# Second norm of the recurrence layer applied by ScalarE, and its feed-forward mix split between ScalarE and VectorE

## The diff under test

The class of the second norm becomes the one that ScalarE applies: VectorE also negates the mean, GpSimd also makes the product of the negated mean and the reciprocal deviation, and ScalarE does the four tiles as the first thing in `body(b)`. GpSimd takes the power of the second norm ahead of that of the first norm. After the copy to `xn2T` ScalarE multiplies it by `ffn_mix_k` into `now2`; VectorE adds `past_share` (1 - `ffn_mix_k`, made once) times the token before, in one operation in place of two. The small buffers for this move some addresses.

```diff
@@ -1696,7 +1696,6 @@
     k_bank, v_bank, r_bank, x1_bank = banks[7], banks[1], banks[6], banks[2]
     f_bank, kv_bank = (banks[4], banks[3]), banks[5]
     norm_x, xs, xnT = first.norm, first.xs, first.xnT
-    norm_1 = Norm(small, sem, "norm_1", minus_half, None)
     yn_done = sem("yn_done")
     norm_3 = NormOnAct(small, sem, "norm_3", minus_half, None, yn_done)
     tanh_r = sb("tanh_r", [C, TOK])
@@ -1706,6 +1705,7 @@
     numer = sb("numer", [C, 1 + TOK])
     denom = sb("denom", [C, 1 + TOK])
     minus_first = small("minus_first", [C, 1])
+    past_share = small("past_share", [C, 1])
     diff = sb("diff", [C, TOK])
     args = sb("args", [C, 4, TOK])
     exps = sb("exps", [C, 4, TOK])
@@ -1720,7 +1720,7 @@
     gated = sb("gated", [C, TOK])
     x1 = late("x1", [P, TILES, C])
     xhat2 = late("xhat2", [P, TILES, C])
-    step2 = late("step2", [C, TOK])
+    now2 = late("now2", [C, TOK])
     xk2 = late("xk2", [C, TOK])
     relu = late("relu", [P, 2, TOK])
     square = late("square", [P, FCH, TOK])
@@ -1748,6 +1748,7 @@
     x1_projected = sem("x1_projected")
     x1_done = sem("x1_done")
     xhat2_done = sem("xhat2_done")
+    norm_1 = NormOnAct(small, sem, "norm_1", minus_half, None, xhat2_done)
     x2T_moved = sem("x2T_moved")
     xn2T_done = sem("xn2T_done")
     mixed2 = sem("mixed2")
@@ -1797,10 +1798,10 @@
                 past(b + 1, 1)
             if b >= 2:
                 add(b - 2)
+            if after >= 1:
+                norm_1.take_power(pool, b + 1)
             if after >= 3:
                 norm_x.take_power(pool, b + 3)
-            if after >= 1:
-                norm_1.take_power(pool, b + 1)
             if after == 2:
                 r.norm.take_power(pool, 0)
             if after == 1:
@@ -1812,8 +1813,8 @@
         past(0, 1)
         before.last_power(pool)
         before.last_add(pool)
+        norm_1.take_power(pool, 0)
         norm_x.take_power(pool, 2)
-        norm_1.take_power(pool, 0)
         for b in range(SEQS):
             body(b)
         add(SEQS - 2)
@@ -1848,6 +1849,12 @@
             act.wait_ge(x2T_moved, b + 1)
             act.activation(xn2T[:, 1:1 + TOK], x1_bank[:, :], ACT.Identity, scale=w["g2"][:, :],
                            bias=w["b2"][:, :]).then_inc(xn2T_done, 1)
+
+        def mix_now(b):
+            act.wait_ge(xn2T_done, 2 * b + 1)
+            if b >= 1:
+                act.wait_ge(mixed2, b)
+            act.activation(now2[:, :], xn2T[:, 1:1 + TOK], ACT.Copy, scale=w["ffn_mix_k"][:, :]).then_inc(xn2T_done, 1)
 
         def squares(b):
             for f in range(FCH):
@@ -1873,11 +1880,13 @@
 
         def body(b):
             after = SEQS - 1 - b
+            norm_1.apply(act, b, lambda t: xhat2[:, t, :], lambda t: x1[:, t, :])
             if after >= 2:
                 first.apply_x(act, b + 2)
             if after == 1:
                 r.normalize(act, 0, first=True)
             move_x2T(b)
+            mix_now(b)
             if after >= 1:
                 distance(b + 1, 0)
                 distance(b + 1, 1)
@@ -1907,7 +1916,7 @@
         act.activation(exp_decay[:, :], w["decay"][:, :], ACT.Exp).then_inc(decay_done, 1)
         first.apply_x(act, 1)
         first.scale_xs(act, 1)
-        act.wait_ge(decay_done, 3)
+        act.wait_ge(decay_done, 4)
         distance(0, 0)
         distance(0, 1)
         for n in range(4):
@@ -1949,7 +1958,7 @@
             mm.then_inc(x2T_moved, 1)
 
         def project_gate(b):
-            pe.wait_ge(xn2T_done, b + 1)
+            pe.wait_ge(xn2T_done, 2 * b + 1)
             for t in range(TILES):
                 for n in range(2):
                     mm = pe.matmul(x1_bank[:, t * P:(t + 1) * P], xn2T[:, t * P + 1 - n:(t + 1) * P + 1 - n],
@@ -1957,7 +1966,7 @@
             mm.then_inc(gate_projected, 1)
 
         def ffn(b):
-            pe.wait_ge(mixed2, 2 * b + 2)
+            pe.wait_ge(mixed2, b + 1)
             if b == 0:
                 pe.wait_ge(before.yn_done, 4 * SEQS)
             for f in range(FCH + LAG):
@@ -2061,13 +2070,9 @@
                .then_inc(x1_done, 1)
 
         def mix2(b):
-            dve.wait_ge(xn2T_done, b + 1)
-            dve.tensor_tensor(step2[:, :], xn2T[:, 1:1 + TOK], xn2T[:, 0:TOK], ALU.subtract)\
-               .then_inc(mixed2, 1)
-            dve.wait_ge(mixed2, 2 * b + 1)
-
-            dve.scalar_tensor_tensor(out=xk2[:, :], in0=step2[:, :], scalar=w["ffn_mix_k"][:, :],
-                                     in1=xn2T[:, 0:TOK], op0=ALU.mult, op1=ALU.add).then_inc(mixed2, 1)
+            dve.wait_ge(xn2T_done, 2 * b + 2)
+            dve.scalar_tensor_tensor(out=xk2[:, :], in0=xn2T[:, 0:TOK], scalar=past_share[:, :], in1=now2[:, :],
+                                     op0=ALU.mult, op1=ALU.add).then_inc(mixed2, 1)
 
         def add_ffn(b):
             dve.wait_ge(kv_done, b + 1)
@@ -2094,7 +2099,6 @@
             after = SEQS - 1 - b
             if after >= 1:
                 scan_top(b + 1)
-            norm_1.apply(dve, b, lambda t: xhat2[:, t, :], lambda t: x1[:, t, :], xhat2_done)
             if after >= 1:
                 subtract_top(b + 1)
                 clip(b + 1, 0)
@@ -2128,10 +2132,11 @@
         dve.wait_ge(decay_done, 1)
         dve.tensor_scalar(decay[:, :], exp_decay[:, :], -1.0, None, ALU.mult).then_inc(decay_done, 1)
         dve.wait_ge(weights_loaded, weights_count)
+        dve.tensor_scalar(past_share[:, :], w["ffn_mix_k"][:, :], -1.0, 1.0, ALU.mult, ALU.add).then_inc(decay_done, 1)
         dve.tensor_scalar(minus_first[:, :], w["first"][:, :], -1.0, None, ALU.mult).then_inc(decay_done, 1)
         dve.wait_ge(first.rstd_2_done, 1)
         first.second_variance(dve, 1)
-        dve.wait_ge(decay_done, 2)
+        dve.wait_ge(decay_done, 3)
         scan_top(0)
         subtract_top(0)
         for n in range(2):
@@ -2271,7 +2276,7 @@
 
 
         free, end = -(-nc.sbuf_base // 32) * 32, nc.sbuf_usable_end // 32 * 32
-        middle, right = free + 62 * 1024, free + 103 * 1024
+        middle, right = free + 62 * 1024, free + 103 * 1024 + 256
         attention_area = Area(nc, free, end)
         sw_area = Area(nc, free, middle)
         kept_area = Area(nc, middle, right)
@@ -2287,8 +2292,8 @@
         low2 = {"w1": kept_area("low_w1", [C, E1 + 1, P], FP32R)[:, :, :]}
         weights2 = {"w1": w2["w1"][:, :, :]}
         high2_done, low2_done = sem("high2_done"), sem("low2_done")
-        rwkv_small_area = Area(nc, kept_area.at, kept_area.at + 640)
-        kept_area.at += 640
+        rwkv_small_area = Area(nc, kept_area.at, kept_area.at + 768)
+        kept_area.at += 768
         relu_area = Area(nc, kept_area.at, end)
         rwkv_front = RwkvFront(nc, kept_area, ctx, banks[0], x, added[1], ident, minus_half, w1, weights_1a,
                                weights_1a_count)
```

## The program it belongs to

```python
def _L1_attn_ref(x, ...):
    ...
    xn = layer_norm(x, ln1_g, ln1_b)
    xx = token_shift(xn)
    ...
    rwkv = sr * wkv(time_decay, time_first, k, v)
    x = x + jnp.einsum('btd,cd->btc', rwkv, Wo)
    xn2 = layer_norm(x, ln2_g, ln2_b)
    xx2 = token_shift(xn2)                      # the token before, 0 for the first
    xk2 = xn2 * ffn_mix_k + xx2 * (1.0 - ffn_mix_k)
    xr2 = xn2 * ffn_mix_r + xx2 * (1.0 - ffn_mix_r)
    kf = jnp.square(jax.nn.relu(jnp.einsum('btc,fc->btf', xk2, Wk_ffn)))
    kv = jnp.einsum('btf,cf->btc', kf, Wv_ffn)
    x = x + jax.nn.sigmoid(jnp.einsum('btc,dc->btd', xr2, Wr_ffn)) * kv
    return x
```

## Baseline

| | before |
|---|---|
| median of 3 runs | 858.96 us (857.57 to 859.21) |
| the profiled execution's own time | 857.16 us |
| its span | 855.4 us |
| mean granted TensorE clock | 0.932 |
| PE busy | 696.1 us (81%) |
| DVE busy | 676.6 us (79%) |
| ACT busy | 471.4 us (55%) |
| POOL busy | 462.7 us (54%) |
| 540 to 560 us: busy of PE, DVE, ACT, POOL | 17.83, 18.68, 13.01, 11.10 us of 20 |

### Profiler output for the unedited kernel

One profiled execution on the slowest core, in us unless ns is written; L12 is line 12 of the kernel. 1 busy time (PEld: TensorE's weight loads), 2 busy tenths in 40 slices (PEclk: granted clock), 3 DMA queues, 4 the chain that ended last, 5 costly groups with the idle time before them and its releaser, 6 DMA issues.

```text
span 855.4 us, 16093 instructions
## 1 busy us (share of the span) xinstructions
PE 696.1 (81%) x5728; PEld 518.6 (61%) x5728; DVE 676.6 (79%) x1802; ACT 471.4 (55%) x939; POOL 462.7 (54%) x487
## 2 busy tenths in 40 slices
PE   3676998898786778888857888887569999999994
PEld 1345776676565667776535555555357777877773
DVE  4466778786875697888788989988768998898974
ACT  4324455555455235434626666765356667877664
POOL 7334455555566356565654454553445566565554
PEclk9579899999999889999979999988789999999998
DMA  5416224742200112211100000000035335534450
GB/s 146 91 27 123 51 49 100 144 90 48 54 4 3 50 51 67 85 51 54 48 1 0 1 1 0 2 0 1 0 126 189 122 137 198 173 122 166 149 186 25
DMA packets 40640, 62.73 MB, mean 73 GB/s; under 512 B 7976, under 2 KB 32184, under 8 KB 37488
## 3 DMA queue, kind: packets, MB, share of 16 engines
q1 hardware_dynamic: 32816, 58.72, 23.9%
q10 hardware_dynamic: 7744, 2.99, 1.8%
HBM read 46.24 MB, written 2.47 MB: 57 GB/s over the span
## 4 chain that ended last, share of the span: by engine, by line
PE 29%; DVE 29%; POOL 14%; issue 12%; ACT 6%; DMA 5%; SPq 4%; POOLq 0%; ACTq 0%; DVEq 0%
PE bank L1465 5%; POOL re_weighed_low L1335 5%; DMA at_q_rows<-at_max_partsT 4%; PE bank L878 2%; DVE sw_gated L1176 2%; PE bank L879 2%; PE bank L880 2%; PE bank L480 2%; PE bank L511 2%; PE bank L485 2%; SPq L236 2%; PE bank L462 2%; DVE sw_hidden L1186 2%; PE bank L527 1%; DVE re_weighed_low L1331 1%
## 5 line engine op out<-in xcount | busy, mean ns | idle before, releaser
L279 POOL TENSOR_SCALAR_AFFINE_SELECT at_probs<-at_probs 128x512 f32<-128x512 f32 x128 | 81.0, 635 | 105.6 <-ACT at_probs L381 104.7
L619 DVE TENSOR_REDUCE at_neg_max<-bank 128x4 f32<-128x512 f32 x128 | 86.2, 686 | 60.8 <-PE bank L485 59.8
L1335 POOL TENSOR_TENSOR re_weighed_low<-re_weighed,re_weighed_high 128x512 fp32r<-128x512 f32 x64 | 86.2, 1347 | 84.0 <-ACT re_weighed_high L1398 73.9
L381 ACT ACTIVATE at_probs<-bank 128x512 f32<-128x512 f32 x128 | 75.8, 594 | 90.2 <-PE bank L511 90.0
L1524 DVE SCALAR_TENSOR_TENSOR re_weighed<-bank,b,re_coefs 128x512 f32<-128x512 f32 x120 | 87.7, 743 | 16.1 <-PE bank L880 13.7
L1398 ACT ACTIVATE re_weighed_high<-re_weighed 128x512 fp32r<-128x512 f32 x128 | 77.7, 627 | 19.2 <-DVE re_weighed L1524 9.9
L1393 ACT ACTIVATE re_weighed<-re_weighed 128x512 f32<-128x512 f32 x64 | 40.3, 629 | 46.4 <-DVE re_weighed L1524 46.4
L1027 POOL TENSOR_TENSOR sw_weighed<-sw_hidden,sw_coefs 128x512 f32<-128x512 f32 x32 | 41.1, 1284 | 45.0 <-DVE sw_hidden L1186 44.9
L480 PE MATMUL bank<-at_mask,ident_bf 128*128 128x512 bf16 x128 | 52.2, 407 | 11.5 <-DVE at_neg_max L619 7.8
L1331 DVE SCALAR_TENSOR_TENSOR re_weighed_low<-re_weighed,re_weighed_high 128x512 fp32r<-128x512 f32 x64 | 61.0, 953 | 0.0
L511 PE MATMUL bank<-at_q_rows,at_k_rows 128*128 128x128 bf16 x512 | 50.2, 223 | 11.6 <-DMA at_q_rows<-at_max_partsT 9.5
(11 more groups left out here) (302 smaller groups left out, 1970.3 us busy)
## 6 DMA issues: line engine op xcount, KB each, us to landing
re_coefs<-rer_coefs_kept SPq DMA_DIRECT2D x24, 1280.0 KB, 7.1
sw_coefs<-swr_coefs_kept SPq DMA_DIRECT2D x64, 128.0 KB, 2.9
at_q_rows<-at_q SPq DMA_DIRECT2D x48, 128.0 KB
at_k_rows<-at_k SPq DMA_DIRECT2D x48, 128.0 KB
out<-x_tokens SPq DMA_DIRECT2D x8, 256.0 KB, 2.5
w<-in_L_ffn_eW ACTq DMA_DIRECT2D x2, 960.0 KB
at_q_rows<-at_max_partsT SPq DMA_DIRECT2D x48, 8.0 KB, 2.4
x_tokens<-in_L_attn_x SPq DMA_DIRECT2D x1, 256.0 KB, 2.9
```

What stands on the lines that cost most here:

```text
L279: pool.affine_select(out=slot, in_=slot, compare_op=ALU.is_ge, fill=0.0, base=0, pattern=[[0, GROUP], [1, P]], channel_multiplier=-1)\
L381: act.activation(probs[:, n % PROBS, :], key_bank[u % 2][:, :], ACT.Exp, scale=SCALE)\
L619: dve.tensor_reduce(neg_max[:, t, g * GROUP:(g + 1) * GROUP], score_bank[u % 2][:, :].rearrange("p (j k) -> p j k", k=P), AX.X, ALU.max, n ...
L1335: low = engine.tensor_tensor(weighed_low[:, s, :], weighed[:, i % HIDDEN, :], weighed_high[:, s, :].bitcast(FP32), ALU.subtract)
```

## On the chip

Slower: a run takes 1.8% more time than it did.

| | before | after |
|---|---|---|
| median | 858.29 us (4 runs, 857.57 to 859.21) | 874.14 us (4 runs, 870.14 to 874.73) |
| ratio to before, 95% interval | | 1.0178 (1.0155 to 1.0201) |
| the profiled execution's own time, its span | 857.16, 855.4 us | 874.23, 872.5 us |
| mean granted TensorE clock | 0.932 | 0.918 |
| DVE busy, ACT busy, POOL busy | 676.6, 471.4, 462.7 us | 662.8, 489.8, 463.7 us |

The kernel became 15.9 us slower. VectorE has 13.8 us less work, ScalarE 18.4 us more.

A forecast was written before the change was run, and what follows sets the result against it. The prediction took a loop through all engines, none full throughout, to set a sequence's time. It summed 859.0 + 10.2 - 0.5 = 868.7 us and named 868.5 us, with 864.5 to 873 in 8 cases of 10.

The forecast's parts named there:

- The loop as the bound: Where the change acts, no engine is full for the whole time; a loop through all engines sets a sequence's time.
- The copy 1.9 us later, mix and scan 1.7 us later: ScalarE's queue: copy to `xn2T` ends about 1.9 us later, VectorE's single mix and the scan about 1.7 us later.
- So GpSimd's past products start about 1.7 us later: GpSimd in the loop: its past products start about 1.7 us later, and VectorE's freed time is spent waiting.
- 6 x 1.7 = 10.2 us: Loop, six sequences: each takes about 1.7 us more, 10.2 us in all.
- The seventh sequence at nothing: Seventh sequence: its copy already waited for another norm on ScalarE, so no loss was counted.
- 0.5 us back in the last sequence: Last sequence: no norm stands ahead of its copy on ScalarE, so it may give back 0.5 us.
- The strongest way to the other side: VectorE's work alone holds the loop: 1.8 us less per sequence, about 847 us; faster by over 0.2% got 0.06.

## Afterwards

### Why the prediction missed the size

**The main cause.** The kernel lost 15.9 us by the medians, 17.1 us between the two profiled spans. Of these the loop over the sequences makes 12.8 us (from the first to the last variance of the second norm 174.61 in place of 161.78 us). It became longer because ScalarE, not VectorE, applies the second norm, in a queue in which the copy to `xn2T` and then the exponentials stand behind it. With the norm alone moved the kernel took 872.67 us; with the mix alone split it took 858.97 us (before: 857.96 us beside both). With nothing moved, and only idle activations ahead of the copy that make it as late as the change does, it took 872.37 us against 856.96 us, and 174.94 us for the loop. So the loss is the delay of the copy, and the 1.8 us per sequence that VectorE is relieved of are worth nothing: it now waits 26.3 us in all for ScalarE's product, where it waited 3.0 us for ScalarE's copy before. These waits, of the kernel before and of the kernel after (who waited for what: us in total, times, longest):

```profile
DVE rk_step L2065 <- ACT rk_xn2T L1849: 3.0, 3, 1.5
```

```profile
DVE rk_xk L2074 <- ACT rk_now L1857: 26.3, 8, 4.4
...
POOL rk_past L1776 <- ACT rk_exps L1845: 12.7, 5, 9.0
```

The rest of the 17.1 us, 4.3 us, lies ahead of the loop (1.07) and behind it (3.20). No run ties it to the change, as is told below.

**The loop as the bound: right.** The prediction said that a chain through all engines, not VectorE's work, sets a sequence's time. The kernel with idle activations shows it: VectorE's work is that of before, and the loop grew by 13.2 us.

**The copy 1.9 us later, mix and scan 1.7 us later: right.** Counted from the second norm's variance in a middle sequence, the copy ended at 5.33 in place of 3.44 us, the mix at 6.87 in place of 5.14, the scan `denom` at 9.96 in place of 8.24. About 1.04 us of the copy's delay go with the norm on ScalarE, GpSimd's added product ahead of it included, and 0.85 us with the first norm's applying ahead of the copy: in the last sequence, which has none, the copy ended at 4.48 us.

**"So GpSimd's past products start about 1.7 us later": the step that failed in the loop.** The past products need the scan `denom` and one of the last two exponentials. The prediction saw that the exponentials would come 1.9 to 2.5 us later against a small slack, and then let the scan alone set the start. It had read one sequence in which the scan did; in four of the first six sequences it was the exponentials already before, and in all six after. In that sequence they came 2.81 us later, ended 0.88 us behind the scan, and GpSimd started 2.53 us later. Before:

```profile
543.10 0.60 ACT L1867 ACTIVATE rk_tanh_g<-bank 128x512 f32<-128x512 f32 x1 [0.70 <-PE bank L1955]
...
543.59 1.14 ACT L1844 ACTIVATE rk_exps<-rk_args 128x512 f32<-128x512 f32 x2
...
543.72 1.22 DVE L2032 TENSOR_TENSOR_SCAN rk_denom<-rk_exps 128x512 f32<-128x512 f32 x1
```

After:

```profile
554.98 1.22 DVE L2041 TENSOR_TENSOR_SCAN rk_denom<-rk_exps 128x512 f32<-128x512 f32 x1
...
555.44 0.60 ACT L1874 ACTIVATE rk_tanh_g<-bank 128x512 f32<-128x512 f32 x1 [0.85 <-PE bank L1964]
...
555.94 1.14 ACT L1845 ACTIVATE rk_exps<-rk_args 128x512 f32<-128x512 f32 x2
```

Over the first six sequences the past products started 2.83, 2.34, 1.66, 2.17, 2.53 and 1.74 us later, and the sequences took 2.53, 2.40, 1.48, 2.06, 2.42 and 1.75 us more: the two go together. The sum's term "6 x 1.7 = 10.2 us" measured 12.64 us, 2.1 us a sequence.

What makes the exponentials later than the copy is TensorE. ScalarE's order puts the tanh of the gate projection ahead of the last two exponentials, and the projection ran longer at the low clock. The stretches of the projection in this sequence, with TensorE's busy time, its granted clock, the DMA share and GB/s, before (0.68: the first 1.0 us at 2.4 GHz, the rest at 1.2):

```profile
540.20:543.10 2.90, 2.90 (x17) 0.68 0.00 0
```

After (0.50: 1.2 GHz throughout):

```profile
549.90:551.60 1.70, 0.00 (x0) 0.50 0.00 0
551.60:555.40 3.80, 3.78 (x17) 0.50 0.00 0
```

That is 0.9 us more, and with the copy's 1.89 us it gives the 2.8 us of the exponentials. Over the first six sequences the projection took 2.05 to 3.78 us before (17.9 us in all) and 3.41 to 3.78 after (21.9). With the tanh behind the exponentials in both kernels the difference over the seven sequences' loop is 10.64 us (171.02 less 160.38), near the 10.2 that the prediction had summed for the scan alone; as they are it is 12.83 us (174.61 less 161.78). The 2.2 us between are this wait.

The Trainium skill, "TensorE: Matmul & The Clock Gate", section "Part 1: The HAM clock gate", says that TensorE's clock has two levels, 1.2 and 2.4 GHz, set by how busy the engine has been. The trace agrees in direction. Before, the clock fell at about 541.2 us, inside the projection, behind two stretches without a matmul (1.79 and 0.87 us) around the transposes. After, it fell earlier against the same work, during the transposes (0.63 in the second row), behind 2.3 us with next to no matmul:

```profile
545.90:548.20 2.30, 0.07 (x1) 1.00 0.00 0
548.20:549.90 1.70, 1.58 (x4) 0.63 0.00 0
```

So a delay can cost more than its own length: 2.1 us a sequence for a scan that is 1.7 us later.

**The seventh sequence at nothing: right** (0.19 us).

**0.5 us back in the last sequence: wrong.** Its copy did come earlier, by 0.32 us. But from its variance to the end the kernel took 3.20 us more, 2.44 of them in its first feed-forward matmuls (5.28 in place of 2.84 us, granted clock 0.51 in place of 1.00). Whether the change causes this is open, and the other kernels speak against it. This last stretch took 248.05 us before and 251.25 after. It took 249.09 us with the norm alone moved and 249.46 with the mix alone split. With the idle activations it took 248.76 us (matmuls in 2.84 us), and with the whole change and the tanh later 248.54 (2.84 us), though both have the late copy. With the whole change and the two norms exchanged on ScalarE it took 251.35 (5.32 us), and 251.68 in the kernel before with only the tanh moved, where the copy is not late (5.22 us, granted clock 0.52). I take it as a phase of the clock that any shift of the loop can hit, which no run here shows.

**The strongest way to the other side** (847 us, if VectorE's work alone held the loop) did not happen. The idle activations on ScalarE exclude it: they left VectorE's work as it was, and the kernel became 15.4 us slower.

In sum: 12.64 us in place of 10.2; 3.20 in place of -0.5; 0.19 in place of 0; and 1.07 us ahead of the first variance, a difference that stood at 1.08 us at 362 us of the span already, ahead of all changed work. The larger miss is that of the last stretch, 3.7 us, and it may be bad luck; the one in the loop is 2.4 us. The range ended at 873 us and the time was 874.14. Taken from that time, the one miss would leave about 870.4 us and the other about 871.7, so it took both to leave the range. The sum gave 868.7 us, the figure named was 868.5.

### What to carry to other kernels

An engine that is 79% busy may still not be the one to relieve: first find what the next operation in the loop waits for, and in whose queue it stands. When work moves to a less busy engine, write down that engine's order from the moment the moved work becomes ready, with everything that stands between it and the loop's next link; here two norms of about 1.65 us each came ahead of a copy that all else followed, and made it 1.9 us later. Read the slack in every sequence and not in one: here the scan came last in the sequence that was read, and the exponentials in four of six. Where a later operation stands behind a matmul group in the same queue, price that group at the slow clock too: here 16 matmuls took 2.05 to 3.78 us before, and 3.41 to 3.78 us with the longer wait ahead of them.

### What the runs showed of the hardware

- The same norm of four 128x128 f32 tiles took 1.11 us on VectorE (one `TENSOR_SCALAR` each) and 1.65 us on ScalarE (one `ACTIVATE` each). The Trainium skill, "VectorE: DVE Perf Modes", section "Mode 2×_2P — use both read ports for one tensor", says that an fp32 `tensor_scalar` gets twice the rate that an fp32 `tensor_tensor` is held to. The trace agrees in direction: at 128x512, 0.88 us for two `TENSOR_SCALAR` (L2027), 0.68 us for one `TENSOR_TENSOR` (L2065). So the change took from VectorE an operation that it does cheaply.
- Where GpSimd's past product and VectorE's scan `numer` overlapped, the one that started later took longer. Before, in the sequence at 536.70 us, the product started 0.47 us ahead and took 1.27 us, the scan 1.88. After, in the one at 546.24 us, it started 0.34 us behind the scan and took 1.95 us, the scan 1.23; the next sum was then the shorter (1.27 in place of 2.07 us). From the start of the product to VectorE's reciprocal it was 3.45 us in the first case and 3.34 in the second: it moved time but added none.
- A move that leaves all work as it was can lose by the clock what it gains: the kernel before, with only the tanh of the gate projection behind the last exponentials, gained 1.4 us in the loop and lost 3.6 us behind it, 2.4 of them in six matmuls at 1.2 in place of 2.4 GHz (5.22 in place of 2.84 us).
